# Routing tokens to lists of their two experts, with eight routing groups, in a two-layer transformer kernel

### Which function is being tuned?

```python
xf = xn.reshape(-1, C)                       # xn: modulated layer norm of x
gate_logits = xf @ w_gate                    # E = 4 experts
topk_logits, topk_idx = jax.lax.top_k(gate_logits, TOP_K)          # TOP_K = 2
gates = jax.nn.softmax(topk_logits, axis=-1)
cw = jnp.sum(jax.nn.one_hot(topk_idx, NUM_EXPERTS, dtype=xf.dtype) * gates[..., None], axis=1)
hmid = jax.nn.gelu(jnp.einsum('tc,ech->eth', xf, w1) + b1[:, None, :], approximate=True)
eo = jnp.einsum('eth,ehc->etc', hmid, w2) + b2[:, None, :]
moe = jnp.einsum('te,etc->tc', cw, eo).reshape(B, N, C)
return x + g_mlp[:, None, :] * moe
```

### What was edited?

Layer 1's projection stage and MLP stage become one `experts_stage`. In it the 16 tiles of 128 tokens pass through eight groups of two (`ROUTED`): projection, norm, logits, choice of two experts, the weights, and a slot number for each token in each of its experts' lists, from counts by matmul. GpSimd scatters each token's row (normed values, four weights, a flag and the token's number) by indirect DMA to `T.slots` in DRAM, once for each of its two experts; X goes to `T.acc` in DRAM. Then 19 blocks of 256 slots follow: 16 blocks' worth of rows, and 3 for lists that do not end on a block. For each block the rows are loaded and turned, and its expert's already split first weights (2.80 MB) are loaded from DRAM; which expert it is, an engine reads from a table into a register. Second weights of all four experts stay in SBUF; GpSimd splits a third of one at a time, expert 0's ahead of the scatters, the others' ahead of the first three blocks' additions. The result of a block is added to `T.acc` by two indirect DMAs, each waiting for the one before, and at the end `T.acc` is copied to the output. Layer 0's MLP stage also fills `T.slots` with blank rows (10.5 MB) and loads, splits and stores layer 1's first weights (5.3 MB in, 11.2 MB out). The loops over the blocks of the experts are written out. The dense loop over experts and the old routing code go.

```diff
+I32 = mybir.dt.int32
+U32 = mybir.dt.uint32
+EBLK = 256
+ETILES = EBLK // P
+SLOTS_PER_E = TOKENS
+TOP_K = 2
+EBLOCKS = TOP_K * TOKENS // EBLK + E - 1
+DEAD_BLOCKS = EBLOCKS - TOP_K * TOKENS // EBLK
+SLOT_ROWS = E * SLOTS_PER_E + DEAD_BLOCKS * EBLK
+CW_AT, FLAG_AT, ID_AT = C, C + E, C + E + 1
...
+            def load(n):
+                e, k = pieces[n]
+                if k < FULL:
+                    sp.dma_start(raw[n % 2][:], following.w1[e, k * P:(k + 1) * P]).then_inc(raw_in[n % 2], 16)
...
+            sp.wait_ge(blank_ready, 1)
+            sp.dma_start(T.slots.rearrange("(k p) r -> p k r", p=P),
+                         blank[:].rearrange("p (o r) -> p o r", o=1).broadcast_to([P, SLOT_ROWS // P, ROW])
+                         ).then_inc(blank_out, 16)
+            sp.dma_start(T.acc[TOKENS:TOKENS + P], blank[:, 0:C]).then_inc(blank_out, 16)
+            for n, (e, k) in enumerate(pieces):
+                sp.wait_ge(next_split, n + 1)
+                if k < FULL:
+                    sp.dma_start(T.w1_scr[e, :, HI + k], parts[n % 2][:, 0, :].bitcast(F32)).then_inc(parts_out[n % 2], 16)
+                    sp.dma_start(T.w1_scr[e, :, LO + k], parts[n % 2][:, 1, :].bitcast(F32)).then_inc(parts_out[n % 2], 16)
+                else:
...
-                split_expert(nc, pool, S, w1[e % SETS], w2[e % SETS], e - 1)
...
+                pool.wait_ge(raw_in[n % 2], moved(n, n))
+                if n >= 2:
+                    pool.wait_ge(parts_out[n % 2], stored(n, n - 2))
+                nc.gpsimd.tensor_copy(w[0:r, 0, :], f32[0:r]).then_inc(next_hi, 1)
+                pool.wait_ge(next_hi, n + 1)
+                at, lo = (slice(0, P), 1) if k < FULL else (W_LO, 0)
+                nc.gpsimd.tensor_tensor(w[at, lo, :], f32[at], w[at, 0, :].bitcast(F32), ALU.subtract
+                                        ).then_inc(next_split, 1)
...
+def experts_stage(nc, T, own, scope, l, W, out):
+    w2all = own(scope, "w2_parts", [P, E, 2, NF, C], F32R)
+    w1 = [own(scope, f"w1_parts{n}_", [P, SLOT, FF], F32R) for n in range(2)]
...
+        @block.vector
+        def _(dve):
+            def update(i):
+                j0, n = ROUTED[i]
+                for t in range(n):
+                    dve.wait_ge(proj_ready, j0 + t + 1)
+                    x = T.X[:, j0 + t, :]
+                    nc.vector.tensor_tensor(x, psP[(j0 + t) % TPB][:, 0:C], x, ALU.add).then_inc(added, 1)
...
+            def choose(i):
+                n = ROUTED[i][1]
...
+                pair = [P, n, E, E]
+                dve.wait_ge(lg_ready, i + 1)
+                if i:
+                    dve.wait_ge(route_steps, route.n)
+                at = route(nc.vector.tensor_copy(L, psL[:, 0:n * E].rearrange("p (t e) -> p t e", e=E)))
+                seen["logits", i] = at
+                dve.wait_ge(route_steps, at)
+                at_top = route(nc.vector.tensor_reduce(top[:, 0:n], L, AX_X, ALU.max))
+                at_ge = route(nc.vector.tensor_tensor(ge[:, 0:n], L.rearrange("p t (a o) -> p t a o", o=1).broadcast_to(pair),
+                                                      L.rearrange("p t (o c) -> p t o c", o=1).broadcast_to(pair), ALU.is_ge))
+                dve.wait_ge(route_steps, at_top)
+                seen["ex", i] = route(nc.vector.tensor_tensor(ex[:, 0:n], L, over_experts(top[:, 0:n], n), ALU.subtract))
...
+            def place(i):
+                n = ROUTED[i][1]
+                dve.wait_ge(pos_ready, i + 1)
+                at = route(nc.vector.tensor_tensor(slot[:, 0:n], psC[:, 0:n * E].rearrange("p (t e) -> p t e", e=E),
+                                                   first[:].rearrange("p (o e) -> p o e", o=1).broadcast_to([P, n, E]),
+                                                   ALU.add))
+                seen["pos_read", i] = at
+                dve.wait_ge(route_steps, at)
+                at = route(nc.vector.tensor_tensor(S2[:, 0:n], R2[:, 0:n], slot[:, 0:n].rearrange(
...
+            def tables():
+                NM = SLOTS_PER_E // EBLK
+                dve.wait_ge(pos_ready, NG + 1)
+                at = route(nc.vector.tensor_tensor(
+                    over[:], psL[:, CNT:CNT + E].rearrange("p (e o) -> p e o", o=1).broadcast_to([P, E, NM]),
...
+            def split(b, f):
+                k = b * NF + f
+                dve.wait_ge(gelu_ready, k + 1)
+                if k >= RING:
+                    dve.wait_ge(used, k - RING + 1)
+                nc.vector.tensor_copy(hp[k % RING][:, 0, :], g32[k % RING][:]).then_inc(hi_ready, 1)
+                dve.wait_ge(hi_ready, k + 1)
+                nc.vector.tensor_tensor(hp[k % RING][:, 1, :], g32[k % RING][:], hp[k % RING][:, 0, :].bitcast(F32),
+                                        ALU.subtract).then_inc(parts_ready, 1)
...
+            def biased(b, e):
+                dve.wait_ge(used, (b + 1) * NF)
...
+                for t in range(ETILES):
+                    b2e = b2[:, ds(e, 1), :].rearrange("p o c -> p (o c)")
+                    nc.vector.tensor_tensor(yb[:, t, :], psY[(b * ETILES + t) % RING][:, 0:C], b2e, ALU.add
+                                            ).then_inc(yb_ready, 1)
...
+            def weighted(b, e):
+                dve.wait_ge(yb_ready, ETILES * (b + 1))
+                dve.wait_ge(gate_steps, 1 + ETILES * (b + 1))
+                if b >= 2:
+                    dve.wait_ge(added_out, 16 * ETILES * (b - 1))
+                for t in range(ETILES):
+                    cw = xg[b % XG][:, t, ds(e + CW_AT, 1)]
+                    nc.vector.scalar_tensor_tensor(out=y[b % 2][:, t, :], in0=yb[:, t, :], scalar=cw, in1=gfull[:, t, :],
+                                                   op0=ALU.mult, op1=ALU.mult).then_inc(y_ready, 1)
...
+        @block.sync
...
+            def load_w1(e, n):
+                sp.dma_start(w1[n][:, 0:STK, :].bitcast(F32), e[:, 0:STK, :]).then_inc(w1_in[n], 16)
+                sp.dma_start(w1[n][0:STACK, STK, :].bitcast(F32), e[0:STACK, STK, :]).then_inc(w1_in[n], 16)
...
+            def load_rows(b, at):
+                sp.dma_start(xg[b % XG][:], T.slots[ds(at, EBLK)].rearrange("(t p) r -> p t r", p=P)
+                             ).then_inc(xg_in[b % XG], 16)
...
+            for b in range(1, EBLOCKS - 1):
+                sp.wait_ge(up_ready, b * NF)
+                load_w1(w1_of(b + 1), (b + 1) % 2)
+                if b + 2 < EBLOCKS:
+                    sp.wait_ge(added_out, 16 * ETILES * b)
+                    load_rows(b + 2, value(row_of, b + 2, SLOT_ROWS - EBLK))
+            sp.wait_ge(added_out, 16 * ETILES * EBLOCKS)
+            sp.dma_start(out.rearrange("b (q r) c -> (b q) (r c)", r=TILES),
+                         T.acc[0:TOKENS].rearrange("(q r) c -> q (r c)", r=TILES)).then_inc(stored, 16)
+            sp.wait_ge(stored, 16)
...
+        @block.gpsimd
...
+                                        ).then_inc(w2_split, 1)
+            for k in range(KC):
...
+                nc.gpsimd.iota(HR[:, i % 2, 0:n, ID_AT].bitcast(I32), [[P, n]], base=j0 * P, channel_multiplier=1
+                               ).then_inc(filled, 1)
+                pool.wait_ge(filled, 2 * (i + 1))
+                pool.wait_ge(route_steps, seen["slots", i])
+                for t in range(n):
+                    for r in range(TOP_K):
+                        nc.gpsimd.indirect_dma_start(
+                            T.slots[:, :], bass.IndirectOffsetOnAxis(slots[i % 2][:, t, r:r + 1], 0),
+                            HR[:, i % 2, t, :], None).then_inc(row_out[i % 2], 16)
...
+            def add_out(b):
...
+                    pool.wait_ge(y_ready, n + 1)
+                    if n:
+                        pool.wait_ge(added_out, 16 * n)
+                    nc.gpsimd.indirect_dma_start(
+                        T.acc[:, :], bass.IndirectOffsetOnAxis(xg[b % XG][:, t, ID_AT:ID_AT + 1].bitcast(U32), 0),
+                        y[b % 2][:, t, :], None, compute_op=ALU.add).then_inc(added_out, 16)
+            for b in range(EBLOCKS):
+                e = b + 1
+                if e < E:
+                    for k in range(KC):
+                        load_w2(e * KC + k)
+                        split_w2(e * KC + k)
+                add_out(b)
...
+        @block.tensor
...
+            project(0)
+            project(1)
+            for i in range(NG):
+                turn(i)
+                logits(i)
+                if i + 2 < NG:
+                    project(i + 2)
...
+            def turn_rows(b):
+                pe.wait_ge(xg_in[b % XG], 16 * (b // XG + 1))
+                if b:
+                    pe.wait_ge(xparts_ready, KC * b)
+                x = xg[b % XG]
+                for k in range(FULL):
+                    for t in range(ETILES):
+                        last = nc.tensor.transpose(psT[0][:, k * EBLK + t * P:k * EBLK + (t + 1) * P],
+                                                   x[:, t, k * P:(k + 1) * P], T.ident[:])
```

(165 more changed lines are left out.)

700 lines of the change are left out of this document (509 added, 191 removed).

### What does the profiler show before the change?

The page is one execution under the profiler, slowest core; times in us unless marked ns, Lnnn a source line. Parts: engine busy times, 40 slices in busy tenths (PEclk is TensorE's granted clock), DMA queues, the critical chain, the costliest instruction groups (busy, mean ns, idle before and its releaser), DMA issues. The chain is left out here.

```text
span 1719.0 us, 25107 instructions
## 1 busy us (share of the span) xinstructions
PE 1548.9 (90%) x8986; PEld 995.3 (58%) x8986; DVE 1179.4 (69%) x1677; ACT 817.3 (48%) x1478; POOL 313.1 (18%) x380
## 2 busy tenths in 40 slices
PE   4779999999977998879999999978699999899998
PEld 2654333333336897653333333336589888799997
DVE  3658999999926445658999999926655755755554
ACT  0533777777755222533777777754222122222221
POOL 0045222220013000045222220013400500500000
PEclk9886999999999999886999999999799999999999
DMA  6355222230011000365222220011200200100000
GB/s 177 103 172 83 44 44 44 44 43 4 2 32 43 29 0 0 109 168 80 44 44 44 44 44 3 3 28 47 73 25 0 71 2 0 48 0 0 14 14 27
DMA packets 65005, 77.21 MB, mean 45 GB/s; under 512 B 33398, under 2 KB 45752, under 8 KB 64924
## 3 DMA queue, kind: packets, MB, share of 16 engines
q0 software_dynamic: 16896, 28.36, 10.1%
q1 hardware_dynamic: 48028, 47.79, 10.1%
HBM read 53.59 MB, written 21.23 MB: 44 GB/s over the span
## 5 line engine op out<-in xcount | busy, mean ns | idle before, releaser
L805 DVE TENSOR_REDUCE att_neg_max<-att_for_max 128x1 f32<-128x1024 f32 x512 | 601.5, 1220 | 68.4 <-PE att_for_max L880 64.8
L790 ACT ACTIVATE att_probs<-att_scores 128x512 f32<-128x512 f32 x1002 | 522.9, 605 | 207.4 <-PE att_scores L919 207.0
L930 PE MATMUL att_out<-att_probs,V 128*32 128x512 f32 x2048 | 274.5, 608 | 3.9 <-ACT att_probs L790 2.0
L919 PE MATMUL att_scores<-att_QS,att_KS 56*128 56x512 f32 x618 | 227.0, 452 | 18.1 <-ACT att_probs L790 16.1
L880 PE MATMUL att_for_max<-att_KS,att_QS 54*128 54x512 f32 x640 | 241.8, 462 | 0.0
L1337 DVE CAST mlp_hidden_parts<-heads_out 128x512 fp32r<-128x512 f32 x180 | 87.7, 487 | 196.8 <-ACT heads_out L1313 196.1
L1378 PE MATMUL mlp_hidden<-hT,w_parts 128*128 (+1 forms) x756 | 195.2, 404 | 12.6 <-POOLq L1297 8.2
L1313 ACT ACTIVATE heads_out<-mlp_hidden,b 128x512 f32<-128x512 f32 x108 | 74.5, 689 | 269.7 <-PE mlp_hidden L1378 269.7
L919 PEld LDWEIGHTS att_scores<-att_QS,att_KS 56*128 56x128 f32 x618 | 101.1, 184 | 174.3 <-ACT att_probs L790 140.4
L1389 PE MATMUL mlp_y<-w_parts,mlp_hidden_parts 128*128 128x288 f32 x1296 | 187.1, 296 | 10.0 <-DVE mlp_hidden_parts L1339 9.8
L1389 PEld LDWEIGHTS mlp_y<-w_parts,mlp_hidden_parts 128*128 128x128 f32 x1296 | 180.7, 189 | 21.0 <-DVE mlp_hidden_parts L1339 8.3
(11 more groups left out here) (141 smaller groups left out, 1468.7 us busy)
## 6 DMA issues: line engine op xcount, KB each, us to landing
qk_halves<-qkv_qk_parts SPq DMA_DIRECT2D x40, 288.0 KB
att_QS<-qk_halves POOLq DMA_DIRECT2D x120, 72.0 KB, 4.4
att_KS<-qk_halves POOLq DMA_DIRECT2D x60, 144.0 KB, 4.7
QS<-qk_halves POOLq DMA_DIRECT2D x72, 72.0 KB
KS<-qk_halves POOLq DMA_DIRECT2D x36, 144.0 KB
heads_out<-in_L_cond_w_dram SPq DMA_DIRECT2D x9, 432.0 KB
qk_halves<-qkv_qk_parts SPq DMA_DIRECT2D x16, 216.0 KB
heads_out<-in_L_cond_w_dram SPq DMA_DIRECT2D x6, 576.0 KB, 3.6
```

Source lines behind the costliest of these rows:

```text
L790: nc.scalar.activation(PR[st % 2][:, j, :], score_bank(st, n), ACT.Exp, scale=SCALE).then_inc(exp_done, 1)
L805: nc.vector.tensor_reduce(negm[half][:, c:c + 1], psM[ring % 2][:].rearrange("p a n -> p (a n)"), AX_X, ALU.max, negate=True).then_inc(rin ...
L919: nc.tensor.matmul(score_bank(st, n), KS[g % SLOTS][rows, p, k * P:(k + 1) * P], QS[g % SLOTS][rows, half, p, :], start=True, stop=True).t ...
L930: last = nc.tensor.matmul(psO[32 * j:32 * j + 32, :], T.V[:, g, k, 32 * j:32 * j + 32], PR[st % 2][:, j, :], start=(k == 0), stop=(k == KT ...
```

### What were the times without the change?

| | us |
|---|---|
| median of three runs | 1724.72 (1720.17 to 1725.38) |
| the profiled execution's own time | 1720.81 |
| its span | 1719.0 |
| TensorE busy | 1548.9 (90%) |
| VectorE busy | 1179.4 (69%) |
| ScalarE busy | 817.3 (48%) |
| GpSimd busy | 313.1 (18%) |
| mean granted TensorE clock | 0.947 |

### What did the forecast say?

It took TensorE to set the pace in the expert blocks, with loads just keeping up. Sum: 1147 (attention's end) + 10 + 100 + 317 + 25 + 20 = 1619 us; it expected 1620, between 1580 and 1685 us.

### Faster or slower?

Faster: a run takes 2.4% less time than it did.

The changed kernel takes 1681.03 us (median of four runs) against 1723.45 us for the kernel before: ratio 0.976, 95% interval 0.9734 to 0.9785. It is faster by 42 us, where 105 were forecast; the time lies just inside the stated range.

What follows compares the result with a forecast made beforehand.

Steps and rivals of the forecast that it cites:

- all ahead of routing, added: Before routing: blank rows and weight stores may stretch layer 0's MLP by 10 us.
- attention's end to the first expert matmul: Routing stage: eight serial groups at 11 us, with scatter and first load 100 us in all; the old routing took 76.
- 19 blocks, without waits: Expert blocks: 14.7 us of matmuls plus about 1 for turning rows and 1 for register reads, 16.7 each, 317 in all.
- rows late behind GpSimd's splits: Blocks 4 and 5: nine thirds of second weights, split ahead of the first additions, make rows late by about 25 us.
- tail: Kernel's end: the last additions and the copy of the output take 20 us.
- The matmuls: Expert blocks on TensorE: 256 columns cost about 119 ns, a unit 1.63 us, a block of nine units 14.7 us.
- 1 us for reading the expert into registers: Each expert block: reading the expert into registers adds 1 us to the block's 16.7.
- Loads should just keep up: Expert blocks: at about 288 GB/s, 2.8 MB of weights with rows and additions want 12 us of 16.7.
- Routing at 100 us: Routing: eight groups of some thirty small VectorE steps and a TensorE and ScalarE trip, 11 us each; 100 with scatter, first load.

### Why the direction was right and the gain too large

The kernel is faster because TensorE's expert work shrank: from 488 us of dense matmuls, in which it was busy for 97% of the time, to 19 blocks of 256 slots worth 16.1 us each, 306 us, where nothing makes them wait. Blocks of 16.1 us are what it does once the waits are cut, in two different ways (a fourth buffer for the rows, or a sixth of the weights loaded), each with TensorE busy over 99% of the stretch. Of the 182 us so won (488 less 306), 143 are given back: 58 in the stretch of the blocks (364 less 306), 52 in routing, 18 ahead of it and 15 at the end; 40 remain in the profiled execution. Of the 58, TensorE idles 41. The other 17 are matmuls that take longer, nearly all in eight blocks whose mean granted clock is 0.79 to 0.91; where the waits are cut, the clock is 1.00. The forecast had 1619 us from its terms; the profiled span is 1679. Term by term:

| term | forecast us | measured us |
|---|---|---|
| all ahead of routing, added | 10 | 17.7 |
| attention's end to the first expert matmul | 100 | 128.2 |
| 19 blocks, without waits | 317 | 306 |
| rows late behind GpSimd's splits | 25 | 28.7 (blocks 3 and 4) |
| weights late in their queue | 0 | 23.9 (blocks 5 to 17: 16 idle, 8 in slower matmuls) |
| blocks 0 to 2 and the last, over 16.1 us each | 0 | 5.4 |
| tail | 20 | 22.0 |

**The matmuls: right.** The prediction drew a line through the times of 512 and 288 columns to get 119 ns for 256; 120 were measured at the full clock. Its 1 us for reading the expert into registers was too much: the unit in which TensorE reads them takes 1.81 us instead of 1.64. So the term of 317 us was 11 too high, which by luck hid as much of what the others lacked. The dense stage itself ended 7 us before the end of the span, where the prediction let it fill the last 496 us.

**Late rows behind GpSimd's splits: right.** The prediction said that nine thirds of second weights ahead of the additions make the rows of two blocks late by about 25 us. Two blocks took 28.4 and 32.5 us instead of 16.1: TensorE waits 15.5 us in them for rows and 4.1 for weights asked for late, and the mean granted clock is 0.88 and 0.79. Spreading six of those splits over six blocks brought them to 18.5 and 17.8, and the kernel from 1681 to 1658.8 us.

**"Loads should just keep up": the step that failed for the blocks.** It compared bytes with bandwidth, 12 us of transfer in a block of 16.7, and in bytes it was right: the same 190 GB/s flow in blocks that wait and in blocks that do not. It left out when the load may be asked for. The weights stand in SyncE's queue behind rows that wait for an older block's additions, and these take up to 11.3 us instead of about 4 beside the load of weights before them. The blocks settle at 17.1 to 18.9 us. A fourth row buffer, which takes the rows' wait out of the way, brings blocks 9 to 17 to 16.1 to 16.4 us and the kernel, with the splits spread, from 1658.8 to 1638.1; loading a sixth of the weights brings blocks 5 to 17 there too, with additions that land in 5.6 us at worst. Just putting the rows behind the weights does not: they then land in 9.8 us and the kernel takes 1693.0. GpSimd's additions slow beside a load that SyncE started. The Trainium skill says in "DMA: Bandwidth & Descriptors", under "Issuing engines are not separate DMA queues", that transfers which different engines start run on the same 16 DMA engines and interleave; the additions' 11.3 us beside the load, against 5.6 with a sixth of it, agree.

**Routing at 100 us: the largest mis-sized term, 128.2 measured.** The sum had eight groups at 11 us, 88, and 12 for scatter and first load. Where the 88 stood, the trace has 109: 16 us from attention's end to the first logits, and 93 for the seven rounds from there to the last logits. Where the 12 stood, it has 19, from the last logits to the first expert matmul. The 11 us a round was about right for the steps it counted, VectorE's small operations and the trip over TensorE and ScalarE: with the projection cut to a quarter, the later rounds take 11.2 us. In the kernel the projection of a later group stands on TensorE between a group's logits and its positions, 6.2 to 7.2 us in a stage with a mean granted clock of 0.70, and makes rounds of 13.0. The third round takes 18.0 us: GpSimd splits expert 0's second weights first and starts the scatters at 1198.4 us, when the first slots had been ready since 1190.4, and VectorE waits 4.9 us for those scatters to free a buffer. With the projection cut, this wait grew to 11.6 us and took back part of the gain, so that the kernel came only from 1681.0 to 1673.3 us. What the early split and the two ends of the stage are worth was read, not tried.

**Ahead of routing: 17.7 instead of 10.** The forecast's 10 us were for layer 0's MLP, and there the size was right: it takes 122.8 us from first to last hidden matmul instead of 113.3. What had no term are the other 8 us. About 5 of them are lost at the start, where TensorE spreads eight more rows of norm factors one matmul at a time, 0.5 us each. But the forecast put the MLP's cost on the blank rows and the stores of weights, and the trace puts most of it on VectorE, which slows beside GpSimd: the same 36 subtractions of 128x512, before and then after.

```profile
L1339 DVE TENSOR_TENSOR mlp_hidden_parts<-heads_out,mlp_hidden_parts 128x512 fp32r<-128x512 f32 x36 | 24.9, 693 | 1.2
```

```profile
L1264 DVE TENSOR_TENSOR mlp_hidden_parts<-heads_out,mlp_hidden_parts 128x512 fp32r<-128x512 f32 x36 | 43.0, 1193 | 1.2
```

GpSimd is busy for 50 us beside them, where it was idle before. Of the 36, two take 1.5 us, each behind one of GpSimd's casts. Seven take 3.0 us, and each of the seven started during one of GpSimd's own subtractions and ended behind it, as here (start us, us):

```profile
637.66 2.72 POOL L1239 TENSOR_TENSOR mlp_next_w_parts<-mlp_next_w,mlp_next_w_parts 32x1152 fp32r<-32x1152 f32 x1
637.90 3.04 DVE L1264 TENSOR_TENSOR mlp_hidden_parts<-heads_out,mlp_hidden_parts 128x512 fp32r<-128x512 f32 x1
```

The other 27 take 0.69 us as before, also those between 587 and 618 us, while the DMA engines move 319 GB/s for the blank rows and the weights. TensorE waits 6.7 us in all for these subtractions. The Trainium skill's "SBUF — State Buffer", under "Who interferes with whom", has a VectorE instruction with two SBUF inputs contend with a GpSimd instruction that reads SBUF, over a shared port pair that it calls an exclusive lock; the rows agree, with the VectorE instruction ending 0.56 us after GpSimd's. No run took GpSimd's new work out, so what it is worth in the time of that stage stays open, as do the other 3 us of the MLP and some 3 more ahead of routing.

### What carries over to other kernels?

When work shrinks and its operands must be loaded anew, compare more than bytes with time: write down for each load what has to happen before it is asked for, and what stands ahead of it in its queue. If a load waits for a store that the load itself slows, that loop sets the pace though no engine is full; one more buffer cuts it, and swapping the order in the same queue may only move the wait. A serial stage put in place of a parallel one is priced by all its engines in their fixed order, with its first and last round.

### What did the runs show of the hardware?

- A matmul with 256 columns takes 120 ns here at a granted clock of 1.00, in a line with 133 ns for 288 and 234 ns for 512 columns.
- Behind a wait of TensorE of 1.85 us the granted clock was 0.61 over the next 2.6 us, and the block took 17.7 us without a wait in it; behind waits of 1.86 and 2.04 us it stayed at 1.00. In the run with a fourth row buffer, where TensorE does not wait, it was 1.00 from block 10 on.
- A VectorE subtraction of 128x512 with both inputs in SBUF took 0.69 us alone and up to 3.05 us beside a two-input subtraction on GpSimd; 319 GB/s of DMA traffic beside it changed nothing.
- An indirect DMA that adds 128 rows of 1152 bytes to DRAM lands in about 4 us on a quiet queue and in up to 11.3 us beside a load of 2.8 MB started by another engine; GpSimd is busy 1.57 us with each.
- 294 KB land in 2.9 us ahead of 2.8 MB in the same queue and in about 10 us behind them.
- TensorE's read of two table values into registers, inside a running block, cost 0.17 us.
